# Adaptive-layernorm block on one core: gate vectors on VectorE, W2's last chunk ahead of the spread of maxima, h2 of batch 0 turned into its home, two more weight blocks in the preparation

## The diff under test

The gate vectors go from the product to memory as they are (gate_raw), come back as 128 partitions of 64 values, are made by four VectorE instructions and stored to gate_rows, from where they are spread. gate_vector on GpSimd is gone. The bias preparation stands one slot earlier on VectorE, and the start of batch 0's first residual at the end of slot 3. W2's chunk 3 is transformed in slots 6, 7 and 10 (before: 8, 9 and 10), its maxima are spread at slot 11, and it is turned and mixed in slot 13 (before: 13 and 14, behind the spread). Chunk 2 is mixed whole in slot 8. h2 of batch 0 is turned straight into h2t. Blocks 2 and 3 of W1 and W3 are made at the end of the preparation (before: in slot 0 of batch 0), block 5 in slot 3 and turned behind batch 1's z1.

```diff
-W13_SLOT = {2: 0, 3: 0, 4: 1, 5: 2, 6: 4, ...
+W13_SLOT = {4: 1, 5: 3, 6: 4, ...
# SyncE
             def store_mods(k, upto):
                 sp.wait_ge(mod_read, upto)
-                if upto > 2:
-                    sp.wait_ge(gates_made, upto // 3)
                 for n in range(k, upto):
-                    sp.dma_start(mod_rows[:, MOD_ROW[MODS[n]]], mods[:, n % 3]).then_inc(stored, 16)
+                    dst = gate_raw[n // 3] if n in (2, 5) else mod_rows[:, MOD_ROW[MODS[n]]]
+                    sp.dma_start(dst, mods[:, n % 3]).then_inc(stored, 16)
+            def load_gate(g):
+                sp.dma_start(gate_t[:, g], gate_raw[g].rearrange("b d -> (b d)").rearrange("(p k) -> p k", p=P)).then_inc(gate_in, 16)
+            def store_gate(g):
+                sp.wait_ge(gates_made, g + 1)
+                sp.dma_start(gate_rows[g].rearrange("b d -> (b d)").rearrange("(p k) -> p k", p=P), gate_t[:, g]).then_inc(gate_out, 16)
+                sp.wait_ge(gate_out, 16 * (g + 1))
...
             sp.wait_ge(stored, 48)
-            sp.dma_start(ga[:], mod_rows[0, 2].unsqueeze(0).to_broadcast([P, D])).then_inc(mod_in, 16)
+            load_gate(0)
...
-            for t in range(T):
-                turn_z1(0, t)
+            turn_z1(0, 0)
+            turn_z1(0, 1)
+            store_gate(0)
+            sp.dma_start(ga[:], gate_rows[0, 0].unsqueeze(0).to_broadcast([P, D])).then_inc(mod_in, 16)
+            turn_z1(0, 2)
+            turn_z1(0, 3)
...
             load_w13(sp, 3)
+            load_gate(1)
+            store_gate(1)
             load_gb(sp, 0)
...
             turn_w13(sp, 4)
-            turn_w13(sp, 5)
...
             for t in range(T):
                 turn_z1(1, t)
+            turn_w13(sp, 5)
             def turn_h2(b, t):
+                dst = h2t if isinstance(b, int) and b == 0 else h2n
-                sp.dma_start_transpose(h2n[:, :, :, tile(t)]...
+                sp.dma_start_transpose(dst[:, :, :, tile(t)]...
# TensorE
             def up(i, j):
-                if j == 0:
+                if j == 0 and isinstance(i, int) and i == 0:
+                    for turned in h2_in:
+                        pe.wait_ge(turned, 16)
+                elif j == 0:
                     pe.wait_ge(h2_ready, i + 1)
...
                 if j == 7:
                     spread_bounds(2)
-                    mix_w2(2, (0, 1))
                 if j == 8:
-                    mix_w2(2, (2, 3))
-                if j == 12:
+                    mix_w2(2)
+                if j == 10:
                     turn_bounds(3)
+                if j == 11:
+                    spread_bounds(3)
                 if j == 13:
-                    spread_bounds(3)
                     turn_w2(3)
-                if j == 14:
                     mix_w2(3)
# VectorE
+            def gate_vector(g):
+                row = gate_t[:, g]
+                dve.wait_ge(gate_in, 16 * (g + 1))
+                done(dve.tensor_scalar(gate_tmp[:], row, 0.0, 2.0, ALU.is_ge, ALU.mult))
+                done(dve.tensor_scalar(gate_tmp[:], gate_tmp[:], -1.0, None, ALU.add))
+                done(dve.tensor_tensor(row, row, gate_tmp[:], ALU.mult))
+                done(dve.scalar_tensor_tensor(row, row, 0.25, gate_tmp[:], ALU.max, ALU.mult), gates_made)
...
             for j in range(J):
...
+                if j == 10:
+                    q_lo(0, 3, kt)
+                    gate_vector(1)
+                    transform_w2(3, 2)
+                    top_bounds(3)
+                    w13_low(0)
+                if j == 15:
+                    w2_low(3)
+                    hidden_scales()
+                if j == 12:
+                    all_bounds(3)
                 attend(j, 0)
...
                 if j == 2:
                     w2_low(0)
+                    prep_bias()
+                    prep_bias_q()
                     win_low(2)
                     win_low(3)
+                    gate_vector(0)
                 if j == 3:
-                    prep_bias()
-                    prep_bias_q()
                     dve.wait_ge(tables_in, 32)
+                    residual_start(0, 0)
...
                 if j == 6:
                     y_scales()
+                    transform_w2(3, 0)
                 if j == 7:
-                    w2_low(2, (0, 1))
+                    transform_w2(3, 1)
                 if j == 8:
-                    transform_w2(3, 0)
-                    w2_low(2, (2, 3))
+                    w2_low(2)
                     w13_bounds()
-                if j == 9:
-                    transform_w2(3, 1)
-                    w13_low(0)
                 if j == 10:
-                    transform_w2(3, 2)
                     w13_low(1)
-                if j == 12:
-                    top_bounds(3)
-                if j == 13:
-                    hidden_scales()
...
-            w2_low(3)
-            hidden(0, 0)
+            w13_low(2)
             x_stats(0, 1)
+            w13_low(3)
+            hidden(0, 0)
# in attend, slot 15
+                    if isinstance(b, int) and b == 0:
+                        dve.sem_inc(h2_ready, 1)
+                    else:
+                        dve.tensor_copy(h2t[:]..., h2n...).then_inc(h2_ready, 1)
# ScalarE
...
                 if j == 7:
-                    high_w2(2, (0, 1))
                 if j == 8:
-                    high_w2(2, (2, 3))
+                    high_w2(2)
+                if j == 13:
+                    copy_w2(3)        (before: the same call, behind attend(13))
                 if j == J - 1:
+                    w13_high(2)
+                    w13_high(3)
                     act.wait_ge(hid_scales, 1)
```

More of the change, by code:

```diff
@@ L61 @@
 PIECE_B = {4: ["K0"], 5: ["K1"], 6: ["K2"], 7: ["K3"], 8: ["A0"], 9: ["Q2"], 10: ["O0"], 11: ["O2"]}
-W13_SLOT = {2: 0, 3: 0, 4: 1, 5: 2, 6: 4, 7: 5, 8: 6, 9: 7, 10: 8, 11: 8, 12: 9, 13: 9, 14: 10, 15: 10}
+W13_SLOT = {4: 1, 5: 3, 6: 4, 7: 5, 8: 6, 9: 7, 10: 8, 11: 8, 12: 9, 13: 9, 14: 10, 15: 10}
 MODS = [1, 0, 2, 4, 3, 5]
@@ L83, in adaln_block @@
     mod_rows = nc.dram_tensor("mod_rows", [B, 6, D], F32, kind="Internal").ap()
+    gate_raw = nc.dram_tensor("gate_raw", [2, B, D], F32, kind="Internal").ap()
+    gate_rows = nc.dram_tensor("gate_rows", [2, B, D], F32, kind="Internal").ap()
     x1_rows = nc.dram_tensor("x1_rows", [B, P, T, D], F32, kind="Internal").ap()
@@ L131, in adaln_block @@
         ones_row = sb("ones_row", [8, P])
+        gate_t, gate_tmp = sb("gate_t", [P, 2, 64]), sb("gate_tmp", [P, 64])
         top, top_diag = sb("top", [8, 1]), sb("top_diag", [8, 8])
@@ L154, in adaln_block @@
         mods = w13_f32[0:B, 14336:14336 + 3 * D].rearrange("p (m n) -> p m n", m=3)
-        mod_tmp = w13_f32[0:B, 14336 + 3 * D:]
         wmod_raw = [w13_f32[:, 0:2048].rearrange("p (c n) -> p c n", c=C), w13_f32[:, 2048:4096].rearrange("p (c n) -> p c n", c=C)]
@@ L187, in adaln_block @@
         x_in, mod_in, gb_in, stored, spilled, xb_in = map(sem, ("x_in", "mod_in", "gb_in", "stored", "spilled", "xb_in"))
-        silu_c, c_turned, c_copied, mod_made, mod_read, ones_ready, gates_made, gate_chain = map(sem, (
-            "silu_c", "c_turned", "c_copied", "mod_made", "mod_read", "ones_ready", "gates_made", "gate_chain"))
+        silu_c, c_turned, c_copied, mod_made, mod_read, ones_ready, gates_made, gate_in, gate_out = map(sem, (
+            "silu_c", "c_turned", "c_copied", "mod_made", "mod_read", "ones_ready", "gates_made", "gate_in", "gate_out"))
         beta_ready, bias_made, bias_read, in_squares, q_squares, out_squares, q_norms, q_bound, q_read, bias_in, cos_in = map(sem, (
@@ L246, in load_mods @@
         def load_mods(sp, b):
-            for k, dst in enumerate((ca1, sa, ga)):
-                sp.dma_start(dst[:], mod_rows[b, k].unsqueeze(0).to_broadcast([P, D])).then_inc(mod_in, 16)
+            for dst, row in ((ca1, mod_rows[b, 0]), (sa, mod_rows[b, 1]), (ga, gate_rows[0, b])):
+                sp.dma_start(dst[:], row.unsqueeze(0).to_broadcast([P, D])).then_inc(mod_in, 16)
         def load_mods2(sp, b):
@@ L254, in load_gb @@
         def load_gb(sp, b):
-            sp.dma_start(gb[:], mod_rows[b, 3].unsqueeze(0).to_broadcast([P, D])).then_inc(gb_in, 16)
+            sp.dma_start(gb[:], gate_rows[1, b].unsqueeze(0).to_broadcast([P, D])).then_inc(gb_in, 16)
         def w13_blocks(j):
@@ L343, in turn_h2 @@
                 sp.wait_ge(h2_lo, b * T + t + 1)
-                sp.dma_start_transpose(h2n[:, :, :, tile(t)].rearrange("p h c s -> p (h c) s"),
+                dst = h2t if isinstance(b, int) and b == 0 else h2n
+                sp.dma_start_transpose(dst[:, :, :, tile(t)].rearrange("p h c s -> p (h c) s"),
                                        nat[:, t % 2].rearrange("p h d -> p (h d)")).then_inc(h2_in[t], 16)
@@ L776, in hidden_scales @@
             def hidden_scales():
-                all_bounds(3)
```

(18 more changed lines are left out.)

## The program it belongs to

```python
mod = (silu(c) @ wmod).reshape(16, 6, 1, 512)
sa, ca, ga, sb, cb, gb = (mod[:, k] for k in range(6))
ga = (2 * (ga >= 0) - 1) * maximum(abs(ga), 0.25)       # and gb the same
h = layernorm(x) * (1 + ca) + sa                        # x: 16 x 512 x 512
Xn = layernorm(h) * gamma + beta
Q, K, V = split(Xn @ W_in + b_in, 3)                    # W_in: 512 x 1536
K, V = rotary(K, 256), rotary(V, 256)
A = 0.5 * sum(K / norm(K) * V / norm(V), axis=-2) + 0.5
x = x + ga * ((A[:, None, :] * Q) @ W_out + b_out + h)
h = layernorm(x) * (1 + cb) + sb
hidden = fwht(silu(h @ W1.T) * (h @ W3.T))              # W1, W3: 2048 x 512
x = x + gb * (hidden @ W2.T)                            # W2: 512 x 2048
```

## Where the time went without the edit

| | |
|---|---|
| median of 3 runs | 2840.79 us (2840.53 to 2842.35) |
| profiled execution | 2842.16 us, span 2840.4 us |
| TensorE busy | 2762.6 us (97%), 12664 matmuls |
| VectorE busy | 1719.3 us (61%) |
| ScalarE busy | 740.8 us (26%) |
| GpSimd busy | 470.7 us (17%) |
| chain that ended last | TensorE 92%, VectorE 4%, ScalarE 1%, DMA 1% |

### Profiler output for the unedited kernel

One profiled execution on the slowest core, in us unless ns is written; L12 is line 12 of the kernel. 1 busy time (PEld: TensorE's weight loads), 2 busy tenths in 40 slices (PEclk: granted clock), 3 DMA queues, 4 the chain that ended last, 5 costly groups with the idle time before them and its releaser, 6 DMA issues.

```text
span 2840.4 us, 38062 instructions
## 1 busy us (share of the span) xinstructions
PE 2762.6 (97%) x12664; PEld 1257.1 (44%) x12664; DVE 1719.3 (61%) x4403; ACT 740.8 (26%) x1269; POOL 470.7 (17%) x526
## 2 busy tenths in 40 slices
PE   6769999999999999999999999999999999999999
PEld 2334444444444444444444444444444444444444
DVE  7767574664747466474756747475674747567411
ACT  5433322222222222222221222222122222212211
POOL 1202111121111112021121212112121211212011
PEclk8879999999999999999999999999999999999999
DMA  6423330211203021210302112030211203021110
GB/s 243 158 71 67 75 111 1 90 22 56 56 11 100 0 89 22 54 57 11 100 0 89 22 45 67 11 100 0 85 26 31 80 8 97 7 74 38 27 37 15
DMA packets 224679, 160.33 MB, mean 56 GB/s; under 512 B 175152, under 2 KB 176432, under 8 KB 221984
## 3 DMA queue, kind: packets, MB, share of 16 engines
q1 hardware_dynamic: 224544, 159.00, 20.0%
HBM read 83.27 MB, written 33.75 MB: 41 GB/s over the span
## 4 chain that ended last, share of the span: by engine, by line
PE 92%; DVE 4%; ACT 1%; issue 1%; DMA 1%; SPq 1%; POOL 0%; POOLq 0%; DVEq 0%; ACTq 0%
PE gate_ps L515 8%; PE lin_ps L517 8%; PE lin_ps L515 8%; PE gate_ps L516 8%; PE lin_ps L516 8%; PE gate_ps L517 8%; PE acc L540 8%; PE acc L542 8%; PE acc L541 8%; PE bank L515 7%; PE bank L516 7%; PE bank L517 7%; PE acc L508 0%; PE bank L558 0%; PE acc L509 0%
## 5 line engine op out<-in xcount | busy, mean ns | idle before, releaser
L1435 POOL TENSOR_TENSOR hl<-hid,hl 128x512 f16<-128x512 f32 x256 | 309.8, 1210 | 1866.3 <-ACT hl L1251 1866.3
L1035 DVE SCALAR_TENSOR_TENSOR hid<-lin_ps,u,hid 128x512 f32<-128x512 f32 x256 | 192.1, 750 | 492.8 <-PE lin_ps L517 450.2
L515 PE MATMUL gate_ps<-h2t,w 128*128 128x512 f16 x1024 | 388.7, 380 | 3.9 <-DMA w<-z1t 3.8
L540 PE MATMUL acc<-w2t,hl 128*128 128x512 f16 x1024 | 388.1, 379 | 1.2 <-POOL hl L1435 1.2
L516 PE MATMUL gate_ps<-h2t,w 128*128 128x512 f16 x1024 | 388.6, 379 | 0.0
L517 PE MATMUL gate_ps<-h2t,w 128*128 128x512 f16 x1024 | 388.6, 379 | 0.0
L515 PE MATMUL lin_ps<-h2t,w 128*128 128x512 f16 x1024 | 388.1, 379 | 0.0
L541 PE MATMUL acc<-w2t,hl 128*128 128x512 f16 x1024 | 388.1, 379 | 0.0
L517 PE MATMUL lin_ps<-h2t,w 128*128 128x512 f16 x1024 | 388.1, 379 | 0.0
L516 PE MATMUL lin_ps<-h2t,w 128*128 128x512 f16 x1024 | 388.1, 379 | 0.0
L542 PE MATMUL acc<-w2t,hl 128*128 128x512 f16 x1024 | 388.1, 379 | 0.0
(11 more groups left out here) (257 smaller groups left out, 3548.2 us busy)
## 6 DMA issues: line engine op xcount, KB each, us to landing
xa<-in_L_attn_X SPq DMA_DIRECT2D x16, 1024.0 KB, 5.8
x_rows<-xa SPq DMA_DIRECT2D x64, 256.0 KB, 2.2
xb<-x_rows SPq DMA_DIRECT2D x16, 1024.0 KB, 5.7
block_out<-xb SPq DMA_DIRECT2D x64, 256.0 KB, 2.0
ca<-mod_rows SPq DMA_DIRECT2D x32, 256.0 KB, 4.9
sa<-mod_rows SPq DMA_DIRECT2D x32, 256.0 KB, 5.4
w<-in_L_ffn_W SPq DMA_DIRECT2D x8, 1024.0 KB, 7.6
w<-in_L_wmod SPq DMA_DIRECT2D x6, 1024.0 KB, 7.4
```

Of the source, the lines that this page charges most:

```text
L515: pe.matmul(ps, lh, rh, start=k == 0, stop=False)
L540: pe.matmul(acc[t][:], a[0], w[0], start=j == 0, stop=False)
L1035: dve.scalar_tensor_tensor(hid[:], lin_ps[:], u13[:, J + j:J + j + 1], hid[:], ALU.mult, ALU.mult).then_inc(hid_done, 1)
L1435: pool.tensor_tensor(hl[:, j % 2, 1], hid[:], hl[:, j % 2, 0], ALU.subtract).then_inc(lo_done, 1)
```

## Expected

TensorE's work in the loops bounds the kernel, so earlier preparation (before about 250 us) counts one for one: 17 us gained, about 1 us each lost to gates and a hold-up, leaving 15 to 16 us; 2825 us, range 2819 to 2832 us.

## Measured

The edit saved 0.78% of the run time.

The changed kernel takes 2818.16 us (2817.71 to 2819.32, median of 4 runs) against 2840.66 us before: the ratio is 0.9922, with a 95% interval of 0.991 to 0.9933. That is 22.5 us less; the forecast was 2825 us, in a range from 2819 to 2832 us. The profiled execution took 2819.32 us, with a span of 2817.2 us.

What follows compares the result with a forecast made beforehand.

Steps and rivals of the forecast that it cites:

- W2's last chunk no longer sets the start of the up-projections: End of preparation: 13.2 us maxima wait goes, h2's landing sets the first up-projection, from 202.8 to about 191 us, 12 us gained.
- h2 earlier by 4.5 us: VectorE's chain in batch 0: h2 lands near 191 us, not 195.30 us, with two transforms no longer ahead of its steps.
- The transforms: VectorE: last low half of Q and second residual no longer stand behind transforms of W2's chunk 3; 4.5 us for both.
- The gate's round trip costs 1 us net: Batch 0's gate vector through memory twice: ga lands near 88 us, residual_start stalls some 5 us, about 1 us is left.
- Blocks 2, 3 and 5: Blocks 2 and 3 in the preparation remove the 3.8 us wait at 219.72 us; block 5 behind z1 gives about 1 us.
- A hold-up of 1 us before the first hidden product: Low half of W2's last chunk and two blocks, ahead of that product, may hold up TensorE by about 1 us more.

## Afterwards

### Why the prediction was too cautious

The kernel became 22.5 us faster, and 15.8 us had been forecast (2825 us against the median of 2840.79 us known then). The direction and the places of the gain were right; the size was not, because h2 of batch 0, the input of the first up-projection, came 9.8 us earlier, and not 4.5 us.

The main cause of the measured gain is where the preparation of the weights stands in the engines' ordered lists; three moves of it carry most. With chunk 2 of W2 alone mixed half in slot 7 and half in slot 8 again, ahead of attention work that was ready, the kernel took 2824.03 us, 5.9 us more. With W2's last chunk alone spread, turned and mixed behind batch 0's second statistics again, which puts its mix behind h2, it took 2824.9 us, 6.7 us more. With the weight blocks 2, 3 and 5 alone made late again it took 2826.01 us, 7.9 us more. A fourth part hardly counts: with the gate vectors alone back on GpSimd it took 2818.88 us, 0.7 us more. The four add up to 21.2 us of the 22.5 us by medians, and to 18.2 us of the 23.2 us by the spans of the traces. They were undone one by one from the changed kernel, so the sum is no proof that they are independent; h2's direct turn and the earlier bias were not tried alone.

Point by point:

- **W2's last chunk no longer sets the start of the up-projections: right.** The prediction said that the 13.2 us wait for the maxima and the mix behind it would go, and h2's landing would set the start of the first up-projection. The wait shrank to 0.97 us, and TensorE waited for h2's landing (2.51 us) at 185.61 us. With this chunk alone put back the wait was 12.4 us and the start came 5.2 us later.

- **h2 earlier by 4.5 us: wrong, it was 9.8 us.** This is the step that failed. The prediction took the gain from two of VectorE's transforms of W2's chunk 3, which had stood ahead of the last low half of Q and of the second residual, and it left the mix of chunk 2 out of the sum. Before, TensorE stood 9.07 us in slot 7 for ScalarE's copy of chunk 2, which was itself behind a wait of 7.95 us for the load of W1 and W3, and the fourth V stood behind that mix:

```profile
119.50 0.63 ACT L1209 ACTIVATE hl<-w 128x512 f16<-128x512 f32 x1 [7.95 <-DMA w<-in_L_ffn_W]
```

```profile
124.30 2.04 PE L508 MATMUL acc<-h2t,had 128*128 128x512 f32 x2 [9.07 <-ACT h2t L1234]
```

```profile
132.04 0.75 DVE L890 SCALAR_TENSOR_TENSOR vt<-bank,cols,bias_v 128x512 f32<-128x512 f32 x1 [5.03 <-PE bank L517]
```

  With the whole mix in slot 8, the fourth V and K run inside the wait. With the mix split again, the fourth V was taken 4.0 us later, the last low half of h2 and the first up-projection came 5.0 us later, and the kernel took 5.9 us more. These 5.0 us are nearly all of the 5.3 us by which h2 beat its forecast. The other 4.8 us of h2 were there with the mix split too; that they are close to the forecast is in part luck, as the next point shows. Of the gain, 4.2 us were there at the third V already, behind the earlier bias and the moved gates, of which the prediction had the gates down as a net loss (with the gates back on GpSimd h2 came 1.5 us later; the earlier bias was not undone alone).

- **The transforms: the gain was counted and the price was not.** The last low half of Q came 2.2 us sooner after the one ahead of it than before, and the second residual 2.4 us sooner after the first: 4.6 us where 4.5 us were forecast. But the same transforms now stand on the same engine right ahead of the fourth V (from 122.84 us, 1.23 and 1.22 us) and of the columns of A (from 136.18 us, twice 1.22 us), and VectorE takes that V and these columns right behind them, without a wait in between. With the transforms and block 0 put back beside the split mix (maxima spread in slot 12), the columns of A came 3.4 us sooner, the second residual and h2's last low half 1.3 us later, and the kernel took 2824.42 us, only 0.4 us more than with the mix alone split. So their move was worth little there; with the mix whole it was not undone alone.

- **TensorE's clock made the wait dearer, which the sum did not hold.** In the stretch from 112 to 120 us of the kernel with the split mix, TensorE does nothing and its granted clock is 0.50, the 1.2 GHz level. It is still 0.50 over the next 4 us, in which the mix runs; in the changed kernel, which fills the wait, it is 1.00 there, the 2.4 GHz level. Split mix:

```profile
112.00:120.00 8.00, 0.00 (x0) 0.00 (x0) 6.89 (x24) 4.65 (x13) 2.26 (x4) 0.50 1.03 387
120.00:124.00 4.00, 3.88 (x5) 1.84 (x6) 3.55 (x18) 3.88 (x13) 0.00 (x0) 0.50 0.73 268
```

  The changed kernel:

```profile
112.00:120.00 8.00, 6.08 (x23) 2.23 (x21) 6.89 (x24) 4.51 (x13) 2.27 (x4) 0.87 1.03 386
120.00:124.00 4.00, 3.76 (x10) 1.82 (x10) 3.55 (x18) 3.89 (x13) 0.00 (x0) 1.00 0.76 277
```

  A pair of mixing matmuls takes 1.7 us at the low level and 0.86 us at the high one, by their starts. The four pairs of the half mix took 6.2 us (120.12 to 126.35 us), where four at the high level take 3.4 us. The Trainium skill, "TensorE: Matmul & The Clock Gate", in its part on the clock gate, says that matmuls back to back start twice as far apart while the array is cold as when it is warm, but for a fixed cost of about 2.5 ns each once warm; these pairs agree.

- **The gate's round trip costs 1 us net: too dear.** The prediction had ga land near 88 us and a stall of 5 us. The vector was made at 80.0 us as foreseen, but the store and the load took 4.9 us together, ga was there at 84.9 us, and the stall was 3.6 us. The first V was still taken 0.3 us sooner than before, because the bias now came early and TensorE began that V's product at 80.54 us, and not at 82.77 us. And the move gave something that the prediction did not count: on GpSimd the vectors had slowed VectorE (below), 2.3 us between the second and third V. In all, with the vectors back on GpSimd the kernel took 0.7 us more, within reach of the runs' spread.

- **Blocks 2, 3 and 5: right in kind, about 1 us too small.** The prediction took 4.8 us for the waits for block 2 and for batch 1's z1; the waits behind the preparation fell from 6.3 us to 0.3 us. The third wait, for the first hidden product's low half (1.1 us), went as well, and came back with the blocks made late again.

- **A hold-up of 1 us before the first hidden product: did not come.** The prediction charged it for the low half of W2's last chunk and two blocks, which now stand ahead of that product on VectorE. TensorE's only wait behind the start was 0.3 us, and that late, at 218.88 us, for VectorE in a later slot.

### What to carry to other kernels

On an engine with one ordered list, an early call whose input comes late costs more than its own delay: all ready work behind it waits as well, and here it then ran at the low clock. Look, at each wait of the busiest engine, for what stands next in its list and was ready; here moving half of a mix by one slot was worth 5.9 us. Sum an off-path preparation over every engine that feeds it, and not only where the largest wait is printed; count a piece moved ahead on the same engine at its new place too, since it may only hold up something else. And check a reordering for a wait it makes anew: one spread a slot too early cost 3.9 us.

### What was not expected of the hardware

A two-input instruction of VectorE, started beside a TENSOR_TENSOR of GpSimd, lasted until GpSimd's had ended or a little longer. In the kernel before, the sum into xa that started at 101.63 us took 1.65 us instead of 0.69 us, while GpSimd's TENSOR_TENSOR ran from 101.02 us for 1.71 us. A 128x2 product at 104.79 us took 1.20 us instead of 0.16 us, beside one of 1.26 us from 104.71 us. Before, VectorE and then GpSimd:

```profile
100.19 0.68 DVE L874 TENSOR_TENSOR prod<-prod,bias_o 128x512 f32<-128x512 f32 x1
...
101.63 1.65 DVE L876 TENSOR_TENSOR xa<-xa,prod 128x512 f32<-128x512 f32 x1
```

```profile
99.44 1.49 POOL L1425 TENSOR_SCALAR w<-w 16x512 f32<-16x512 f32 x1
101.02 1.71 POOL L1427 TENSOR_TENSOR w<-w 16x512 f32<-16x512 f32 x1
```

In the changed kernel, with GpSimd idle there, the same two took 0.69 us and 0.16 us; with the gate vectors back on GpSimd, 1.64 us and 1.20 us again. The Trainium skill, "SBUF — State Buffer", in "Who interferes with whom", says that a VectorE instruction with two SBUF inputs contends with a GpSimd instruction that reads SBUF, over ports that they share and that one of them holds as a lock. The TENSOR_TENSOR rows agree. Beside GpSimd's TENSOR_SCALAR, which reads SBUF too, they do not: in the kernel before, two-input instructions of VectorE took their usual time at 100.19 us (0.68 us, beside the one from 99.44 us) and at 104.20 us (0.16 us, beside one from 102.81 us for 1.82 us). There the measured rows decide, with the caution that GpSimd's spans in a trace are rough. A third slow row, a one-input TENSOR_SCALAR of VectorE that took 0.46 us instead of 0.17 us (103.31 us before), stood beside such a TENSOR_SCALAR of GpSimd; why it was slow, no run shows.
